# Attention of a 12-head block: all matmuls as pairs of 64-row array tiles

**Profiler page.** One profiled execution on the slowest core, in us unless ns is written; L12 is line 12 of the kernel. 1 busy time (PEld: TensorE's weight loads), 2 busy tenths in 40 slices (PEclk: granted clock), 3 DMA queues, 4 the chain that ended last, 5 costly groups with the idle time before them and its releaser, 6 DMA issues. The chain is left out here.

```text
span 2925.2 us, 61685 instructions
## 1 busy us (share of the span) xinstructions
PE 2850.9 (97%) x18036; PEld 2809.1 (96%) x18036; DVE 1958.4 (67%) x4320; ACT 1566.8 (54%) x3444; POOL 1235.5 (42%) x1467
## 2 busy tenths in 40 slices
PE   6999998999999999999999999898999999999999
PEld 6999987999999999999999999798999999999999
DVE  7632226999999999999999999675434444443443
ACT  4433226888888888888888888533111111111110
POOL 3200006777777777777777777353000001000000
PEclk9999999999999999999999999999999999999999
DMA  4568785123132231231231310497210115110101
GB/s 156 189 193 245 233 240 158 27 67 71 24 72 48 45 71 35 61 71 27 66 72 24 71 37 20 143 302 233 85 35 33 48 48 206 69 48 32 48 17 49
DMA packets 259262, 272.07 MB, mean 93 GB/s; under 512 B 98241, under 2 KB 228801, under 8 KB 256001
## 3 DMA queue, kind: packets, MB, share of 16 engines
q1 hardware_dynamic: 249872, 229.99, 27.3%
q0 software_dynamic: 9328, 41.29, 4.5%
HBM read 172.36 MB, written 98.87 MB: 93 GB/s over the span
## 5 line engine op out<-in xcount | busy, mean ns | idle before, releaser
L786 POOL TENSOR_TENSOR pr_o<-rel 128x384 f32<-128x384 f32 x864 | 707.9, 841 | 239.2 <-DVE max L869 208.4
L919 ACT ACTIVATE pT_hi<-turn_ps 128x384 fp32r<-128x384 f32 x1296 | 565.8, 489 | 190.0 <-PE turn_ps L832 190.0
L879 DVE TENSOR_TENSOR pT_lo<-turn_ps,pT_hi 128x384 fp32r<-128x384 f32 x1296 | 659.9, 551 | 4.0 <-ACT pT_hi L919 2.9
L931 ACT ACTIVATE probs<-probs,negmax 128x768 f32<-128x768 f32 x648 | 608.2, 939 | 8.7 <-DVE negmax L883 8.7
L820 PE MATMUL score_ps<-keys,queries 128*128 (+1 forms) x2592 | 571.8, 342 | 12.0 <-PEq L200 7.2
L832 PE MATMUL turn_ps<-ident,probs 128*128 128x128 f32 x3888 | 531.8, 273 | 3.0 <-DVE pT_lo L879 2.8
L845 PE MATMUL out_ps<-pT_hi,values 128*128 128x384 f32 x1296 | 490.1, 378 | 0.1
L832 PEld LDWEIGHTS turn_ps<-ident,probs 128*128 128x128 f32 x3888 | 463.7, 140 | 27.6 <-DVE pT_lo L879 5.4
L820 PEld LDWEIGHTS score_ps<-keys,queries 128*128 128x128 f32 x2592 | 461.0, 189 | 15.7 <-issue 8.3
L869 DVE CUSTOM_DVE_ANT_0 probs<-score_ps,pr_o 128x768 f32<-128x768 f32 x432 | 411.8, 953 | 93.0 <-POOL pr_o L786 51.4
L845 PE MATMUL out_ps<-pT_lo,values 128*128 128x384 f32 x1296 | 435.7, 336 | 0.0
(11 more groups left out here) (142 smaller groups left out, 4830.3 us busy)
## 6 DMA issues: line engine op xcount, KB each, us to landing
qk_parts<-qkv_parts SPq DMA_DIRECT2D x72, 384.0 KB, 2.8
keys<-qk_parts SPq DMA_DIRECT2D x48, 576.0 KB, 8.9
ml_raw<-in_w_up SPq DMA_DIRECT2D x16, 1152.0 KB, 6.1
ml_raw<-in_w_down SPq DMA_DIRECT2D x16, 1152.0 KB, 5.4
rel_q<-qk_parts POOLq DMA_DIRECT2D x48, 288.0 KB, 4.7
v_parts<-qkv_parts SPq DMA_DIRECT2D x36, 384.0 KB, 3.6
queries<-qk_parts SPq DMA_DIRECT2D x144, 96.0 KB, 2.4
values<-v_parts SPq DMA_DIRECT2D x36, 384.0 KB, 3.5
```

The costliest lines, as they stand in the source:

```text
L786: last = pool.tensor_tensor(bias[c][:, half * CH:(half + 1) * CH].rearrange("p (a h w) -> p a h w", h=BH, w=BW), rows, cols, ALU.add)
L879: v.tensor_tensor(pT_lo[kt % 6][:, :], turn_ps[kt % 3][:, 0:CH], pT_hi[kt % 6][:, :].bitcast(F32), ALU.subtract).then_inc(lo_done, 1)
L919: act.activation(pT_hi[kt % 6][:, :], turn_ps[kt % 3][:, 0:CH], ACT.Copy).then_inc(hi_done, 1)
L931: act.activation(at, at, ACT.Exp, bias=nmax[tile][:, 0:1], accum_out=sums[p2][:, qt, c:c + 1]).then_inc(exped, 1)
```

**Starting point.**

| | before |
|---|---|
| time, median of 3 runs | 2926.85 us (2924.36 to 2929.19) |
| the profiled execution's own time, and its span | 2926.82 us, 2925.2 us |
| TensorE, matmul busy | 2850.9 us (97%), 18036 instructions |
| TensorE, weight loads busy | 2809.1 us (96%) |
| VectorE busy | 1958.4 us (67%) |
| ScalarE busy | 1566.8 us (54%) |
| GpSimd busy | 1235.5 us (42%) |

**Computes.**

```python
def _block(x, ...):                       # x: 1 x 48 x 48 x 768
    xn = layernorm(x, ln1_g, ln1_b)
    qkv = xn.reshape(B, H * W, C) @ qkv_w + qkv_b
    ...
    attn = jnp.einsum('bqc,bkc->bqk', q * scale, k)
    rel_h = jnp.einsum('bhwc,hkc->bhwk', r_q, Rh)
    rel_w = jnp.einsum('bhwc,wkc->bhwk', r_q, Rw)
    attn = (attn.reshape(B * nh, H, W, H, W) + rel_h[:, :, :, :, None] + rel_w[:, :, :, None, :]).reshape(...)
    attn = jax.nn.softmax(attn, axis=-1)
    out = jnp.einsum('bqk,bkc->bqc', attn, v)
    ...
    x = x + (out @ proj_w + proj_b)
    h = jax.nn.gelu(layernorm(x, ln2_g, ln2_b) @ mlp_w1 + mlp_b1, approximate=False)
    return x + (h @ mlp_w2 + mlp_b2)
```

**Patch.** Each matmul of attention over 128 rows becomes two over 64 rows, one on each half of the array's rows, each with a bank of its own. Scores: the two row halves hold the two halves of a key block, and three products of parts are made (high with high, low query with high key, high query with low key) where there were four. Turns: each half turns 64 of the 128 queries of a tile. Value sums: each half adds the products of 64 of a tile's 128 keys, so there are two partial sums, which the fold turns separately and VectorE adds. Scores have one buffer of two banks, turned tiles two of two banks. The weighing by the reciprocal sums moves from VectorE to GpSimd. Keys are loaded once, not twice. TensorE's loop body covers two heads (12 groups) in place of two groups, and TensorE increments a semaphore ahead of each turned tile.

```diff
@@ -603,9 +602,10 @@
 def load_queries(sp, scr, front, gi, h):
 
     p = gi % 2
-    for part in range(2):
-        sp.dma_start(front["queries"][p][part * HD:(part + 1) * HD, :].bitcast(F32),
-                     scr["qk"][0, part, ds(h * HD, HD), gi * CH:(gi + 1) * CH]).then_inc(front["q_in"][p], 16)
+    for half in range(2):
+        sp.dma_start(front["queries"][p][half * HD:(half + 1) * HD, :, :].bitcast(F32),
+                     scr["qk"][0, :, ds(h * HD, HD), gi * CH:(gi + 1) * CH].rearrange("a p t -> p a t"))\
+            .then_inc(front["q_in"][p], 16)
...
+def load_key_part(sp, scr, front, slot, h, i, sem):
+
+    half, part = i // 2, i % 2
+    to = front["keys"][half * HD:(half + 1) * HD, ds(slot + part * (TOK // 2), TOK // 2)]
+    src = scr["qk"][1, part, ds(h * HD, HD), :].rearrange("p (c j t) -> p j c t", j=2, t=CH)[:, half, :, :]
+    sp.dma_start(to.bitcast(F32).rearrange("p (c t) -> p c t", t=CH), src).then_inc(sem, 16)
...
-        oT = [n_.sb(f"oT{i}", [P, CH]) for i in range(2)]
+        oT = [n_.sb(f"oT{i}", [P, 2, CH]) for i in range(2)]
+        halves = n_.sb("halves", [P, 3, HD])
...
-        score_ps = [n_.ps(f"score_ps{i}", [P, 2, 512]) for i in range(2)]
-        turn_ps = [n_.ps(f"turn_ps{i}", [P, 512]) for i in range(3)]
-        out_ps = n_.ps("out_ps", [P, 512])
+        score_ps = n_.ps("score_ps", [P, 2, 512])
+        turn_ps = [n_.ps(f"turn_ps{i}", [P, 2, 512]) for i in range(2)]
+        out_ps = n_.ps("out_ps", [P, 2, 512])
+        WIDE = CH // 2
+        fold_ps = turn_ps[0][:, :, WIDE:2 * WIDE].rearrange("p r (t d) -> p r t d", d=HD)
+        turned_half = [turn_ps[i][:, :, 0:WIDE].rearrange("p r (t i) -> p r t i", i=HD) for i in range(2)]
+        row_tiles = [slice(0, HD), slice(HD, P)]
+
+        def in_token_order(tile):
+
+            return tile.rearrange("p (t r i) -> p r t i", r=2, i=HD)
...
-                    slot = (h % 2) * 2 * TOK
-                    for dup in range(2):
-                        for part in range(2):
-                            sp.dma_start(keys[dup * HD:(dup + 1) * HD, ds(slot + part * TOK, TOK)].bitcast(F32),
-                                         scr["qk"][1, part, ds(h * HD, HD), :]).then_inc(k_in, 16)
+                    slot = (h % 2) * TOK
+                    for i in range(4):
+                        load_key_part(sp, scr, front, slot, h, i, k_in)
...
+                load_queries(sp, scr, front, 1, 0)
...
+                def weigh(g, p):
+                    pool.wait_ge(summed, g - 1)
+                    pool.wait_ge(inverted, 2 * g - 2)
+                    if not none(g - 4):
+                        pool.wait_ge(o_out[p], 16 * ((g - 2) // 2))
+                    pool.tensor_tensor(o[p][:, :, :], halves[:, :, :],
+                                       rinv[p][:, :].unsqueeze(2).to_broadcast([P, 3, HD]), ALU.mult).then_inc(normed, 1)
+
                 def step(g, p, s):
+                    if s == 7 and not none(g - 2):
+                        weigh(g, p)
...
+                def scores(p, qt, c, slot):
+                    at = slice(qt * P, (qt + 1) * P)
+                    high, low = (slice(slot + a * (TOK // 2) + c * CH, slot + a * (TOK // 2) + (c + 1) * CH) for a in range(2))
+                    for i, (part, at_keys) in enumerate(((0, high), (1, high), (0, low))):
+                        for r, rows in enumerate(row_tiles):
+                            last = pe.matmul(score_ps[:, r, 0:CH], qg[p][rows, part, at], keys[rows, at_keys],
+                                             start=(i == 0), stop=(i == 2))
+                    return last
+
+                def fold(p):
+                    for t in range(3):
+                        for a in range(2):
+                            for r, rows in enumerate(row_tiles):
+                                last = pe.matmul(fold_ps[:, r, t, :], oT[p][rows, a, t * P:(t + 1) * P], con["fold"][rows, :],
+                                                 start=(a == 0), stop=(a == 1))
+                    return last
...
                     if not none(g):
-                        wait(pe, added, n - 1)
-                    if s == 6 and not none(g - 2):
-                        pe.wait_ge(normed, g - 1)
+                        wait(pe, added, n)
+                        scores(p, qt, c, (i // NCH % 2) * TOK).then_inc(scored, 1)
                     if s == 4 and not none(g - 2):
 
                         pe.wait_ge(oT_done, g - 1)
-                        if none(g):
-                            wait(pe, added, 9 * GROUPS)
-                        for t in range(3):
-                            last = pe.matmul(bank[:, t // 2, CH + HD * (t % 2):CH + HD * (t % 2 + 1)],
-                                             oT[p][:, t * P:(t + 1) * P], con["fold"][:, :], start=True, stop=True)
-                        last.then_inc(folded, 1)
-                    if not none(g):
-                        slot = ((g // NCH) % 2) * 2 * TOK
-                        for part in range(2):
-                            for j in range(2):
-                                last = pe.matmul(bank[:, j, 0:CH], qg[p][:, qt * P:(qt + 1) * P],
-                                                 keys[:, ds(slot + (part * TOK + c * KEYS + j * CH), CH)],
-                                                 start=(part == 0), stop=(part == 1))
-                        last.then_inc(scored, 1)
+                        pe.wait_ge(lo_done, TT * (g - 1) + 3 if not none(g - 1) else TT * GROUPS)
+                        fold(p).then_inc(folded, 1)
                     turn = earlier(g, p, s, 11)
+                    if s == 5 and turn and not none(g - 2):
+                        pe.wait_ge(summed, g - 1)
                     if turn:
                         g2, p2, u = turn
                         if u % 3 == 0:
                             pe.wait_ge(exped, 9 * g2 + 6 + u // 3 + 1)
                         for kt in (2 * u, 2 * u + 1):
-                            wait(pe, lo_done, TT * g2 + kt - 2)
+                            wait(pe, lo_done, TT * g2 + kt - 1)
+                            passed(pe, pe_passed)
                             for t in range(3):
-                                last = pe.transpose(turn_ps[kt % 3][:, t * P:(t + 1) * P],
-                                                    probs[3 * p2 + t][:, kt * P:(kt + 1) * P], con["ident"][:, :])
+                                for r, rows in enumerate(row_tiles):
+                                    last = pe.transpose(turn_ps[kt % 2][:, r, t * HD:(t + 1) * HD],
+                                                        probs[3 * p2 + t][rows, kt * P:(kt + 1) * P],
+                                                        con["ident"][rows, rows])
                             last.then_inc(turned, 1)
                     product = earlier(g, p, s, 12)
                     if product:
                         g2, p2, u = product
                         if u % 3 == 0:
-                            pe.wait_ge(v_in[u // 3], 16 * (g2 // NCH) + 16)
+                            back = -((s - 12) // 9)
+                            pe.wait_ge(v_in[u // 3], 16 * (head + (i - back) // NCH) + 16)
                         if u == 0:
                             wait(pe, oT_done, g2)
                         for kt in (2 * u, 2 * u + 1):
                             pe.wait_ge(lo_done, TT * g2 + kt + 1)
                             for q, part in enumerate((pT_hi, pT_lo)):
-                                last = pe.matmul(out_ps[:, 0:CH], values[:, kt, :], part[kt % 6][:, :],
-                                                 start=(kt == 0 and q == 0), stop=(kt == TT - 1 and q == 1))
+                                for r, rows in enumerate(row_tiles):
+                                    last = pe.matmul(out_ps[:, r, 0:CH], values[rows, kt, :], part[kt % 6][rows, :],
+                                                     start=(kt == 0 and q == 0), stop=(kt == TT - 1 and q == 1))
                             last.then_inc(multiplied, 1)
...
-                groups(pe, step)
+                def pair_of_heads(first, head, count):
+                    for i in range(count):
+                        for s in range(9):
+                            step(first + i, i % 2, s, i, head)
+
+                pair_of_heads(0, 0, 2 * NCH)
+                with pe.Fori(1, NH // 2) as pair:
+                    pair_of_heads(2 * NCH * pair, 2 * pair, 2 * NCH)
+                pair_of_heads(GROUPS, NH, 2)
...
-                            in0=bank[:, :, 0:CH], in1=bias[c][:, :].rearrange("p (a b) -> p a b", b=CH),
+                            in0=score_ps[:, :, 0:CH], in1=bias[c][:, :].rearrange("p (a b) -> p a b", b=CH),
                             scale=1.0, scalar=LOWEST, op0=ALU.add, op1=ALU.max,
                             accum_out=mx[tile][:, c:c + 1]).then_inc(added, 1)
...
```

(37 more changed lines are left out.)

**Effect.** Slower: a run takes 4.3% more time than it did.

| | before | after |
|---|---|---|
| time, median | 2928.02 us (2924.36 to 2931.93, 4 runs) | 3054.82 us (3053.53 to 3057.72, 4 runs) |
| ratio, 95% interval | | 1.0434 (1.0416 to 1.0452), slower |
| the profiled execution's own time, and its span | 2926.82 us, 2925.2 us | 3057.72 us, 3056.1 us |

The kernel became 127 us slower. The first part of the page after the change: busy us, share of the span and instructions of each engine.

A forecast was written before the change was run, and what follows sets the result against it. VectorE was to bind after the change: 9 x 1.98 + 0.95 is 18.8 us a group against 19.0, 15 us over 72 groups, 50 with a cheaper fold. It took 33 off 2926.9: 2894 us, range 2845 to 3060.

The forecast's parts named there:

- A pair costs what one whole matmul costs: Attention matmuls: two 64-row tiles side by side take one whole matmul's time; three score products for four save 0.17 us a step.
- The rival named as the strongest way to slower: Turns: the two tiles' loads do not overlap, twelve turns take 1.14 us, kernel near 3230 us; slower in all 0.40.
- TensorE would need 1.88 us: Attention step: TensorE's own work falls from 2.05 to 1.88 us, as scores lose 0.17 us and turns and value sums stay.
- VectorE then binds ... I estimate 1.98: Attention step: VectorE's work of 1.96 us sets the pace, 1.98 with one score bank and two turn buffers, where each side waits.
- 0.9 to 1.0 us of the fold is added: Fold, once a group: twelve pairs take about 1.15 us, of which 0.9 to 1.0 adds to nine steps, unhidden with one score bank.
- half-serial weight loads: Turns: part of the loss if the two tiles' loads do not overlap (kernel near 3230 us), for which the range reached up.

**Why the prediction was wrong.**

**The outcome and its main cause.** The kernel became 127 us slower (3054.8 against 2928.0). A pair of row tiles writes two banks where a whole matmul wrote one, and with the turned tiles at four banks and the value sums at two, two of the eight banks that both kernels use were left for scores. Two things followed. The larger part of the measured growth comes in the steps around the fold (2.09 us a group beyond nine ordinary steps against 0.75 before, 95 us over 71 groups). The fold turns and adds the value sums once per group: it became 24 half-array instructions (1.39 us against 0.58) ahead of the turns, and sat in a bank of the turned tiles, and the kernel let the next turns wait until VectorE had summed it. With that sum moved off the shared bank and to an earlier place the kernel took 3001.3 us (53.5 less); with the fold matmuls also left out in 60 of 72 groups, 2950.3 (another 51.0). And the only score buffer made score and add take turns, so that nothing gained on TensorE could pay for this: the kernel before, changed only to one score buffer with the fold in the freed banks, took 3065.6 us, 137 more. The rest of the growth is outside this: a longer loop body (22.5 us) and a slower start of attention (16.2 us).

**"A pair costs what one whole matmul costs": right, but for the fold.** Twelve half turns took 0.58 us where six whole ones took 0.57, and value pairs started every 0.17 us. The rival named as the strongest way to slower, weight loads of the two tiles one after the other (twelve turns in 1.14 us, 3230 us), did not happen. Only the short pairs of the fold were dearer, 0.116 us against 0.097. The Trainium skill, TensorEngine Tiling (Array Packing), section Tiling Modes, says that different tiles can load weights and multiply in parallel. The trace agrees, with the 0.58 us.

**"TensorE would need 1.88 us": right, and of no use.** An ordinary step took 2.04 us, and TensorE stood about 0.17 us of it ahead of the scores, waiting for VectorE's add.

**"VectorE then binds ... I estimate 1.98": wrong.** The step came out at 2.04 us, against 2.05 before. The prediction took VectorE's own work (1.96 us a step) for the limit and knew of the single score buffer, but put a guess of 0.02 us on it and did not add up the ring: VectorE's add 0.96, 0.06 until the next scores start, scores 0.80, 0.22 until the next add starts. These numbers could be read before the change, the scores from those of before that follow a wait (0.97 us, less 0.17 for the fourth product). With the third score product left out the step fell to about 1.88 us and the kernel to 3007.5 us, though VectorE's work was the same, so VectorE did not hold 2.04; that it was the ring and not TensorE's own work is shown by TensorE's wait for the add. This error is worth 0.06 us in nine steps and 72 groups, 39 us. The Trainium skill, TensorEngine Tiling (Array Packing), section Restrictions and Gotchas, says that row tiles write to different banks and raise the pressure on PSUM. This kernel gives each tile its own bank; no run here put two tiles into one. The second score buffer, which went for these banks, is worth 137 us in the kernel before.

**"0.9 to 1.0 us of the fold is added": the term that failed most.** A group was to be nine steps and 0.95 us; it has 2.09 us beyond nine steps of 2.04, which is 1.14 us more and 82 us in 72 groups. The fold's length was near the estimate (1.39 against 1.15 us). What was left out is that it delays the turns and through them VectorE's low parts, that VectorE's new sum (0.55 us) stands behind these, and that the next turns wait for the sum, a further 1.16 us of idle TensorE. With the sum elsewhere, in place and in bank, a group took 19.69 us in place of 20.45, and the kernel 53.5 us less; how much of this is the bank alone is not shown. Also left out: ScalarE copies two banks of value sums in place of one (0.81 us against 0.49), and the step where it does so takes 2.2 to 2.3 us and not 2.04, with the fold and without it. This is read from the traces; no run changed the copy.

**The loop body and the start: not in the sum.** TensorE's loop body grew from two groups to twelve, and at each of its four repetitions TensorE stood still for 3.0 to 4.6 us (15.9 in all) and went on at a lower granted clock, 0.50 behind the longest of these waits. Together this made 22.5 us, and with a short body (reading one head's keys throughout) the kernel took 3033.3 us, 21.6 less. At the start, with no turns to do, score and add in turn took 2.57 us a step where 1.6 had been enough, at a granted clock of 0.56 in place of 1.00; that is most of 16.2 us, the rest is a first add that came 3.2 us later. The kernel before with one score buffer shows the same there (18.5 us).

**The chances.** The forecast was 33 us less, so the direction was wrong. That 3055 us lies just inside the range of 2845 to 3060 is luck: the range reached up for another reason, half-serial weight loads. The ring and the wait behind the fold could have been worked out from the diff and the trace of before; the jumps at the loop could not be priced from them.

**What stays open.** Pairs with two score buffers were not tried: within the same eight banks, four for scores and two for value sums leave only two for turned tiles. So it isn't shown what the 0.17 us less on TensorE would bring there. The short loop was not put together with the runs on fold and sum. The runs without the fold matmuls and with two score products were single ones; the differences read from them (51 and 47 us) are far above the spread of 2 to 10 us of the kernels that were run four times. That TensorE waits for its instructions at the loop is inferred: the profile names nothing that it waits for.

**What to carry to other kernels.**

When a change takes banks from a buffer between two engines, write the ring of that buffer (work, hand-over, work, hand-over) with durations from the rows, and take them from rows that follow a wait; if it reaches the present step, a faster engine brings nothing. Small matmuls that are issued once per group deserve the same care as the large ones when the next work waits for another engine's read of their bank: place that read early and give it a bank that nobody waits for. Both together brought 53.5 us here; neither was tried alone. Pairs of row tiles cost hardly any time of their own here, but twice the banks for turned tiles and value sums (and with these a longer copy), and a long loop body cost a standstill at each repetition.

**What the runs showed of the hardware.**

- Two 64-row tiles in different banks run side by side in float32r products of 384 columns (0.17 us a pair) and in float32 turns of 64 columns with 128-column weights (0.58 us for six pairs). Even pairs of 64-column fold matmuls took 0.116 us (1.39 / 12), against 0.097 for a whole one.
- A hand-over took 0.06 to 0.15 us from VectorE's add to TensorE's scores and 0.22 us from the scores to the add. With one buffer both stand in the step.
- Four whole score products took 0.96 us from start to modelled end when they followed a wait, and 0.86 to 0.94 when TensorE came to them from other work.
- TensorE stood still for 2.96 to 4.56 us where a body of twelve groups started again, and its next scores ran up to 1.33 us in place of 0.80, at a granted clock of 0.50. With a body of two groups there were no such waits.
